# Another order of the work of each engine inside the group stage of a ViT block with experts

## The diff under test

In the turn of each engine some steps change places; no step is added or left out.

- TensorE: all three head transposes of group i+1 ahead of the transposes of the expert input of group i; the scores ahead of the gate; the second values ahead of the second projection, the third values ahead of the third projection.
- ScalarE: the copies of the head transposes ahead of those of the expert input; the third projection's copies behind the attended values and the shared rows; the high parts behind the copies of the output projection.
- VectorE: the q copy (`heads_t`) ahead of the layer norm `rows`; the maxima ahead of the gate logits; `norms` in two parts; the division ahead of the last norms, the scales and the unit vectors; the low parts of q behind the residual.

```diff
--- before.py
+++ after.py
@@ -1014,15 +1014,13 @@
 
             def turn(i, par, front, first=False):
 
-                heads_t(i + 1, 0)
+                for n in range(3):
+                    heads_t(i + 1, n, first)
                 if not first:
                     experts_input_t(i, par, i * GT + 2 * GT)
-                for n in (1, 2):
-                    heads_t(i + 1, n, first)
+                scores(i + 1)
                 if not first:
                     gate(i)
-                scores(i + 1)
-                if not first:
                     shared_up(i, 0)
                     shared_up(i, 1)
                 scores_t(i + 1, 0)
@@ -1035,14 +1033,14 @@
                 if front:
                     qkv(i + 2, 0)
                 scores_t(i + 1, 2)
+                values(i + 1, 1 - par, 1)
                 if front:
                     qkv(i + 2, 1)
-                values(i + 1, 1 - par, 1)
                 if not first:
                     shared_rows_t(i)
+                values(i + 1, 1 - par, 2)
                 if front:
                     qkv(i + 2, 2)
-                values(i + 1, 1 - par, 2)
                 attended_rows(i + 1, (0, 1))
                 if not first:
                     counts(i)
@@ -1405,12 +1403,11 @@
 
             def turn(i, par, front, first=False):
                 heads_t(i + 1)
+                heads_t_middle(i + 1)
+                heads_t_rest(i + 1)
                 if not first:
                     experts_input_t(i)
                     input_high(i)
-                heads_t_middle(i + 1)
-                heads_t_rest(i + 1)
-                if not first:
                     gate(i)
                     shared_up(i, 0)
                     shared_up(i, 1)
@@ -1427,13 +1424,14 @@
                 exponentials(i + 1, 2)
                 if front:
                     qkv(i + 2, par, 1)
-                    qkv(i + 2, par, 2)
                 attended(i + 1)
                 if not first:
                     shared_rows_t(i)
                 if front:
+                    qkv(i + 2, par, 2)
+                project(i + 1)
+                if front:
                     high_parts(i + 2)
-                project(i + 1)
 
             turn(-1, 1, True, first=True)
             with act.Fori(0, (GROUPS - 2) // 2) as i:
@@ -1887,9 +1885,9 @@
             def rows(g, par, loads):
                 layer_norms(xn2, h_in[:, par, :, :], (s_h_in[par], loads * 32), s_xn2)
 
-            def norms(g):
-
-                for u in range(GT):
+            def norms(g, tiles=range(GT)):
+
+                for u in tiles:
                     dve.wait_ge(s_squares, g * GT + (u + 1))
                     last = dve.tensor_reduce(norm2[:, u, :], qkn2[:, u, :, :], AX.X, ALU.add)
                 link(last)
@@ -2093,14 +2091,14 @@
 
             def turn(i, par, loads, landed, first=False):
                 front = loads is not None
+                heads_t(i + 1)
                 if front:
                     rows(i + 2, par, loads)
-                heads_t(i + 1)
                 if not first:
                     input_low(i)
-                    gate_logits(i)
                 maxima(i + 1)
                 if not first:
+                    gate_logits(i)
                     shared_product(i, (0, 1))
                     gate_probs(i)
                     shared_product(i, (2,))
@@ -2110,15 +2108,17 @@
                     gate_experts(i)
                     choose(i)
                 if front:
-                    norms(i + 2)
-                    scales(i + 2)
-                    unit_qk(i + 2)
+                    norms(i + 2, (0, 1))
                 divide(i + 1)
                 if not first:
                     read_counts(i)
                 if front:
+                    norms(i + 2, (2,))
+                    scales(i + 2)
+                    unit_qk(i + 2)
+                residual(i + 1, 1 - par, not first)
+                if front:
                     low_q(i + 2)
-                residual(i + 1, 1 - par, not first)
                 if not first:
                     place(i, par)
                 expert_rows(i + 1, 1 - par, landed)
@@ -2226,8 +2226,8 @@
...
-STEPS_OF_FIRST_GROUP = 68
-STEPS_OF_A_GROUP = 66
+STEPS_OF_FIRST_GROUP = 69
+STEPS_OF_A_GROUP = 67
```

## What the kernel has to compute

```python
h = tokens_and_first_attention(x)                     # stage 1, image by image
h = concatenate([cls_tok, h], axis=1)                 # (64, 198, 192)

def attn(x):                                          # x = layernorm(h)
    q, k, v = split(x @ in_proj_weight.T + in_proj_bias)
    s = normalize(q) @ normalize(k).T * exp(min(logit_scale, SCALE_MAX))
    return (softmax(s) @ v * head_scale) @ out_w.T + out_b

def ffn(x):                                           # x = layernorm(h)
    w, idx = gate(x)                                  # softmax, 2 of 4 groups, 2 of 8 experts
    routed = sum_over_chosen(w * (swiglu((x@W1+B1) * (x@W3+B3)) @ W2 + B2))
    return routed + swiglu((x@Ws1+Bs1) * (x@Ws3+Bs3)) @ Ws2 + Bs2

h = h + attn(layernorm(h))
h = h + ffn(layernorm(h))
```

## Where the time went without the edit

| | us |
|---|---|
| median of 3 executions | 3951.05 (3944.45 to 3956.52) |
| the profiled execution: time, span | 3956.46, 3954.5 |
| group stage, first to last expert input transpose | 1774.5 to 3439.9 |
| one turn's stretch, 2402.19 to 2456.65 | 54.46 |
| TensorE busy in it | 39.07 |
| VectorE busy in it | 34.75 |
| ScalarE busy in it | 25.76 |
| GpSimd busy in it | 10.30 |
| mean granted TensorE clock in it | 0.84 of full |

### Profiler output for the unedited kernel

One profiled execution on the slowest core, in us unless ns is written; L12 is line 12 of the kernel. 1 busy time (PEld: TensorE's weight loads), 2 busy tenths in 40 slices (PEclk: granted clock), 3 DMA queues, 4 the chain that ended last, 5 costly groups with the idle time before them and its releaser, 6 DMA issues.

```text
span 3954.5 us, 89883 instructions
## 1 busy us (share of the span) xinstructions
PE 3183.7 (81%) x28231; PEld 2700.2 (68%) x28232; DVE 2490.5 (63%) x8313; ACT 1965.5 (50%) x5023; POOL 825.1 (21%) x804
## 2 busy tenths in 40 slices
PE   6898899899988889857777777777777777779994
PEld 5677777777777777746666666566666656578884
DVE  4666666666666666646666666666666666656663
ACT  3455555555555555534554444445444445446663
POOL 1100000000000000021111222211112222158785
PEclk8999999999999999968878888888888788889997
DMA  2111100111111110001000000000000000056677
GB/s 70 43 31 31 31 26 27 31 31 31 31 31 31 31 30 25 19 23 27 19 22 24 25 25 25 25 15 22 25 24 25 25 25 24 19 105 102 101 103 148
DMA packets 138826, 150.45 MB, mean 38 GB/s; under 512 B 19633, under 2 KB 122049, under 8 KB 138472
## 3 DMA queue, kind: packets, MB, share of 16 engines
q1 hardware_dynamic: 96904, 107.12, 10.2%
q0 software_dynamic: 40608, 40.93, 6.6%
q10 hardware_dynamic: 1152, 0.80, 0.1%
HBM read 85.03 MB, written 73.47 MB: 40 GB/s over the span
## 4 chain that ended last, share of the span: by engine, by line
PE 54%; DVE 23%; ACT 11%; issue 10%; SPq 1%; DMA 1%; DVEq 1%; POOL 0%; POOLq 0%; ACTq 0%
PE bank L599 7%; PE bank L1108 6%; DVE row_max L1786 5%; PE bank L819 4%; PE bank L979 3%; PE bank L697 3%; PE bank L925 3%; ACT work L1351 3%; PE bank L703 2%; PE bank L625 2%; ACT work_r L1200 2%; PE bank L1127 2%; PE bank L686 2%; DVE work_r L1778 2%; PE bank L879 2%
## 5 line engine op out<-in xcount | busy, mean ns | idle before, releaser
L1218 ACT ACTIVATE work<-bank 99x396 f32<-99x396 f32 x768 | 346.9, 501 | 540.4 <-PE bank L703 539.5
L1786 DVE TENSOR_REDUCE row_max<-bank 99x2 bf16<-99x396 f32 x768 | 401.5, 565 | 111.8 <-PE bank L686 106.9
L1548 POOL TENSOR_TENSOR work_r<-work,work_r 99x384 fp32r<-99x384 f32 x128 | 110.0, 876 | 1461.0 <-ACT work_r L1200 1461.0
L1643 POOL DMA_INDIRECT acc<-work x216 | 338.0, 1565 | 111.1 <-ACT work L1491 58.2
L697 PE MATMUL bank<-work_r 128*99 128x396 f32 x768 | 318.1, 414 | 39.6 <-DVE row_max L1786 29.7
L686 PE MATMUL bank<-work_r 128*99 128x198 f32 x1536 | 262.2, 280 | 88.5 <-DVE row_max L1786 82.3
L703 PEld LDWEIGHTS bank<-neg_ident,row_max 99*99 99x99 bf16 x3072 | 266.2, 127 | 42.6
L1351 ACT ACTIVATE work<-bank 64x256 f32<-64x256 f32 x594 | 227.8, 383 | 117.4 <-PE bank L896 92.0
L599 PE MATMUL bank<-work 128*99 128x192 f32 x1536 | 281.9, 334 | 1.2 <-ACT work L1176 1.2
L686 PEld LDWEIGHTS bank<-work_r 128*99 128x99 f32 x1536 | 177.8, 166 | 146.1 <-DVE row_max L1786 143.5
L819 PE MATMUL bank<-w_qkv_sb,work 97*128 97x384 f32 x396 | 187.9, 606 | 102.8 <-ACT work L1305 102.0
(11 more groups left out here) (239 smaller groups left out, 8046.1 us busy)
## 6 DMA issues: line engine op xcount, KB each, us to landing
work<-in_x SPq DMA_DIRECT2D x64, 588.0 KB
work<-slots SPq DMA_DIRECT2D x216, 97.0 KB
h_dram<-work SPq DMA_DIRECT2D x64, 148.5 KB
work<-h_dram SPq DMA_DIRECT2D x198, 48.0 KB, 2.2
acc<-work SPq DMA_DIRECT2D x198, 48.0 KB
out<-acc SPq DMA_DIRECT2D x4, 2376.0 KB, 20.7
acc<-work POOLq DMA_INDIRECT x216, 3.6
slots<-work,slot_i POOLq DMA_INDIRECT x198
```

The source lines that it names most:

```text
L1218: act.activation(probs[:, pair_slot(u, p), b, :], bank[4 + b][0:B, 0:2 * SEQ], ACT.Exp)\
L1643: pool.indirect_dma_start(acc[:, :], bass.IndirectOffsetOnAxis(ap=xs[:, r, b, ROW - 1:ROW].bitcast(U32), axis=0), y_x[:, r, b, :], None, c ...
L1786: dve.tensor_reduce(row_max[:, u, b, 2 * p:2 * p + 2], bank[2 + b][0:B, 0:2 * SEQ].rearrange("p (e s) -> p e s", e=2), AX.X, ALU.max).then ...
```

## On the chip

Change in run time: -3.2%.

| | before | after |
|---|---|---|
| median, us | 3952.58 (4 runs, 3944.45 to 3956.52) | 3823.94 (4 runs, 3821.93 to 3827.76) |
| ratio to before | 1 | 0.9678, 95% interval 0.9661 to 0.9696 |
| profiled execution: time, span, us | 3956.46, 3954.5 | 3823.45, 3821.4 |
| first to last expert input transpose, us | 1774.5 to 3439.9 | 1775.8 to 3308.9 |
| one full turn, even and odd, us | 50.9 and 54.7 | 47.7 and 49.3 |

The kernel is 128.6 us faster. The stretch of the group stage is 1665.4 us before and 1533.1 us after, so the whole gain lies in it. The turns alternate: VectorE stands idle for about 2.3 us, with nothing that it waited for, at the end of its loop body, which holds two turns. So every second turn is a long one.

A forecast was written before the change was run, and what follows sets the result against it. No engine was taken as saturated: hand-over waits between TensorE and VectorE bound each group-stage turn. Net some 5 us a turn over 31 turns made 155 us, shaded a little to 3810 us, range 3755 to 3885.

The forecast's parts named there:

- The total: Whole kernel: 3810 us, 3755 to 3885, from net some 5 us of each group-stage turn; faster by over 0.3% given 0.92.
- The head: Start of the turn: q copy ahead of row layer norm, scores some 6 us earlier, gate logits behind maxima; 1.6 us gained.
- the mean clock of 0.84: TensorE's mean granted clock in the group stage, which may shift; the reason given for shading the sum a little.
- the wait of 2.35 us ahead of the scores: Group-stage turn: TensorE waits 2.35 us for the q copy ahead of the scores, one of four waits the change touches.
- The values: Values ahead of the second projection: ScalarE's third exponentials and the third projection come about 2 us sooner.
- The division: Largest term: division ahead of last norms and Newton steps; output projection and residual begin about 9 us earlier, shifts included.
- free beside the projection: VectorE's norms, Newton steps and unit vectors, about 5.5 us, would run beside the output projection at no cost.
- The low parts: Low parts, 2.59 us, move from beside the output projection to behind the residual, ahead of the expert layer norm; given back.
- The turn: Group-stage turn of about 54.5 us, TensorE busy 39.1 and VectorE 34.8, from which the saving for 31 turns was read.
- The strongest way to be slower: Expert layer norm and gate logits bound the loop, adding 2.6 and 0.4 us a turn, division's gain swallowed; about 4040 us.

## Looking back

### Why the prediction was right, and where it was not

**The main cause is the order of values and projections.** TensorE now multiplies the second and third part of the attention's values ahead of the second and third q, k, v projection, and ScalarE copies the third projection out later. With this part alone, put on the kernel before, the time went from 3950.7 to 3809.3 us, 141 us or 4.5 us a turn, more than the whole change (129 us). In the kernel before, ScalarE had to copy the second projection out before TensorE could begin the third, and that copy stood behind the third exponentials, which waited for the second values, which TensorE had put behind the second projection. The timeline of ScalarE before shows it:

```profile
2425.66 0.35 ACT L1305 ACTIVATE work<-bank 128x192 f32<-128x192 f32 x1
2428.81 2.38 ACT L1351 ACTIVATE work<-bank 64x256 f32<-64x256 f32 x6 [2.80 <-PE bank L896]
2431.22 0.49 ACT L1302 ACTIVATE work<-bank 128x384 f32<-128x384 f32 x1
```

ScalarE stood idle for 2.80 us until the second values were there; in the kernel after the same exponentials begin 0.41 us after the copy ahead of them:

```profile
2427.20 0.35 ACT L1303 ACTIVATE work<-bank 128x192 f32<-128x192 f32 x1
2427.95 2.38 ACT L1349 ACTIVATE work<-bank 64x256 f32<-64x256 f32 x6 [0.41 <-PE bank L896]
```

The way from the first transposed scores to the end of the third projection fell from 20.1 to 16.0 us with the values alone. The wait ahead of the third projection is 2.7 us shorter (2.89 us before, 0.17 after), and the projection itself 1.7 us (3.87 us in the median before, 2.17 after); the third values, 0.86 us, now stand inside this stretch and take a part of it back. The pace was read as granted clock in single turns: 0.56 in one where the projection took 3.88 us, 1.00 in one where it took 2.18. The Trainium skill, "TensorE: Matmul & The Clock Gate", section "HAM oscillation — how this bites in real kernels", says that a wait for a DMA between bursts of matmuls can put TensorE back to half rate, so that the next burst starts slowly. Here it was a wait for ScalarE, and the traces agree in part: behind the same 2.89 us the projection took between 2.17 and 4.19 us in the kernel before, and without the wait 2.17 or 2.18 us in every turn.

The account by runs, from the old order: values alone 141 us; the division, with the low and high parts that moved with it, 93 us more (3809 to 3716 us); the new head of the turn 108 us lost (3716 to 3824 us). That the sum comes out near the measured 129 us shows nothing, as these steps lead from the one kernel to the other; only the sizes of the parts are found here. In the other order the division alone gave 52 us and the values on top 183 us (3899 to 3716 us), so the values are the larger part either way. With the old head and the other parts new the kernel took 3715.85 us, the fastest of all that were measured.

Point by point:

- **The total** (3810 us, 3755 to 3885) held: 3823.9 us, 4.1 us a turn where 5 were summed. But that the number held is luck, as two terms missed in opposite directions: division and values gave 7.6 us a turn where the sum has 3.4, and the head cost 3.5 us where the sum has a gain of 1.6.
- **The head** (scores earlier, gate logits later, net 1.6 us gained) had the wrong sign. This is the step that failed. The scores did come some 6 us earlier, counted from the expert input transposes, but nothing on TensorE needed them so early: what follows them, the shared products, waits for VectorE's split of the expert input. Against the kernel with the old head and the other parts new, the first shared product came only 0.3 us sooner behind the residual, and the first transposed scores 2.8 us later, in even turns. TensorE did its gate and scores at once and then stood idle for 3.18 us (1.3 to 2.8 us in odd turns); the products started at 1.2 GHz, waited another 0.93 us for the gate logits behind the maxima, and with them the transposed scores ran slowly. Moving the gate logits back ahead of the maxima, alone, won 80 us; putting the whole head back won 108 us. The prediction saw the wait for the gate logits but priced it without the clock, although the mean clock of 0.84 was quoted. It also took the wait of 2.35 us ahead of the scores for one that the change would touch. It had been read from an odd turn, where it comes from VectorE's idle time of some 2.3 us at the end of its loop body: the odd turns show 2.0 to 2.8 us of it before and 1.9 to 2.7 after.
- **The values** (about 2 us for third exponentials and third projection coming sooner) had the right mechanism and half the size: 4.5 us a turn. The projection's slower pace behind the wait, 1.7 us in the median, was left out.
- **The division** (the largest term, output projection about 9 us earlier with all shifts) was ranked wrongly. Taken ahead of the last norms and with the low and high parts moved, it gave by itself 52 us, 1.7 us a turn, and 93 us, 3.0 a turn, where the values were in place. The way from the third projection to the output projection did fall from 6.7 to 1.1 us, but from the output projection's first transpose to the end of the residual it stayed nearly the same, 8.3 to 8.4 us before and 8.0 to 8.2 after. Before, the output projection ended this stretch, near half pace (7.1 us in the median, granted 0.55 in the turn read); after, it was VectorE's last norm, Newton steps and unit vectors, which the prediction called free beside the projection. They would have been free beside one of 7 us; at full pace it took 4.4 us and VectorE came last.
- **The low parts** (2.59 us given back for their place behind the residual): they took 2.66 us and do count, but not for their place. With them ahead of the residual again, and all else as in the kernel after, the time was 24 us worse, so their new place costs nothing by itself: from the division on VectorE works with no pause over 0.3 us, and the low parts count wherever they stand.
- **The turn** that the sum was read from (54.5 us) was one of the long ones; half of the turns took 50.9 us before. The long ones lost 5.4 us, the short ones 3.2 us. A saving read from a long turn and applied to all 31 is too large.
- **The strongest way to be slower** (about 4040 us) did not come, but its parts were real: the gate logits did bind, at 2.6 us a turn and not 0.4, and the low parts did join VectorE's chain.

How much of the head's remaining 28 us is the order on TensorE, how much that on ScalarE and how much that on VectorE was not tried.

### What to carry to other kernels

Where two engines feed each other in turns, look for the step of one that holds back what the other needs next: here one matmul group of 0.86 us, put one place earlier, freed the exponentials, the copy behind them and the next projection. Judge a move by what waits for its result; work that is only ready sooner, as the scores here, leaves a gap where it used to fill one, and on TensorE a gap can be paid again in the matmuls behind it, as the one for the gate logits was here (0.93 us of gap, 2.5 us of stretch). Read an even and an odd turn before a saving is multiplied, and when a change has several parts, price them apart: this one held a part that cost 108 us.

### What the runs showed of the hardware

- A gap of 0.93 us between two shared products, which ran at 1.2 GHz, cost 2.17 us over the 54 matmuls around it in the turns shown and 2.5 us in the median; the granted clock there was 0.62 with it and 0.70 without. Moving the one VectorE step that caused it was worth 80 us over the whole kernel, 2.6 us a turn.
- Behind one and the same wait of 2.89 us the third projection's matmuls took from 2.17 to 4.19 us, turn by turn, 3.87 in the median; without the wait it took 2.17 or 2.18 us in every turn.
- The mean granted clock of a turn says little: it was 0.84 in a long turn before (54.46 us) and 0.87 in the short one behind it (50.92 us), and 0.79 and 0.82 in a long and a short one after (49.29 and 47.66 us), where the turns are shorter. What changed is which matmuls met the lower level.
- VectorE stood idle for about 2.3 us at the end of each pass of its loop, every second turn, in all nine kernels, 2.0 to 2.4 us in the medians. Before, the turns with it were 3.8 us longer than the others, after only 1.6 us.
